# One kernel, several regroupings: order of TensorE's and GpSimd's waits, last batch's residual sum in PSUM

### What is the reference?

```python
x = x + 0.5 * moe(layernorm(x))
x = x + ssm(layernorm(x))
x = x + 0.5 * moe(layernorm(x))

def moe(inputs):                      # top-1, 160 places for each expert
    logits = tokens @ gate_w
    probs = softmax(logits); expert_idx = argmax(probs)
    mask1 = one_hot(expert_idx, E)
    pos = cumsum(mask1, axis=0) - 1   # over all tokens, in order
    sec_mask = mask1[:, :, None] * one_hot(pos, CAP)[:, None, :]
    expert_input = einsum('tec,td->ecd', sec_mask, tokens)
    h = relu(einsum('ecd,edf->ecf', expert_input, w1))
    expert_output = einsum('ecf,efd->ecd', h, w2)
    return einsum('tec,ecd->td', probs[:, :, None] * sec_mask, expert_output)

def ssm(u):                           # h = W h + B u, W an orthogonal circulant matrix given by its FFT
    Bu = einsum('bsd,nd->bsn', u, B_w)
    hs = scan(h -> ifft(lambdas * fft(h)).real + bu_t)
    return einsum('sbn,dn->bsd', hs, C_w) + D * u
```

### What does the change do?

`hot_parts` cuts the codes of the first layer into four parts in place of two. In `slots`, the gate products (`l`) stand elsewhere among TensorE's steps, the first two ahead of `d0`, and VectorE's step `l0` stands ahead of `d2`. Eight more filler products (`keep_warm`) run ahead of the first `place`. The gate products of the input take batches 4 and 5 ahead of `turn_logits(0)`. GpSimd waits for `indexed` last. Half of batch 1 is normalised by VectorE, as half of batch 0 was. At the recurrence's end, TensorE runs `within_pairs(LAST)` ahead of the early logits, and `within_rest` and `read_out` ahead of `rank(1, 1)`; `add_rows` is new and adds x1 to the last batch's output in PSUM by products with the identity; ScalarE copies the sum out. VectorE's `add_back` of the batch before the last moves behind `encode_place(1, 1)`, and its store goes last. The products of `keep_warm(14)` write another bank.

```diff
         def hot_parts(n, k):
             t0, t1 = (b * TB for b in PIECES[n][k])
-            return [(t0, (t0 + t1) // 2), ((t0 + t1) // 2, t1)]
+            cuts = 4 if n == 0 else 2
+            return [(t0 + (t1 - t0) * i // cuts, t0 + (t1 - t0) * (i + 1) // cuts) for i in range(cuts)]
         def parts_before(n, k):
             return sum(len(hot_parts(m, j)) for m in range(2) for j in range(len(PIECES[m])) if (m, j) < (n, k))
...
         uT_ps, uT_sb, v_ps, vq_sb, va_r, vb_r, z_r = (sem(n) for n in ("uT_ps", "uT_sb", "v_ps", "vq_sb", "va_r",
                                                                        "vb_r", "z_r"))
         first_table, first_ps, u_half = sem("first_table"), sem("first_ps"), sem("u_half")
+        x2_ps, x2_last = sem("x2_ps"), sem("x2_last")
         zc_r, zs_r, state_r, lag_ps, y_ps, y_read, x2_r = (sem(n) for n in ("zc_r", "zs_r", "state_r", "lag_ps",
                                                                             "y_ps", "y_read", "x2_r"))
...
-        pe_steps = steps("i0 x1 i1 x2 u0 i2 d0 i3 u1 i4 l0 l1 u2 i5 d1 i6 i7 l2 l3 l4 l5 u3 i8 i9 d2 l6 l7 l8 l9 "
+        pe_steps = steps("i0 x1 i1 x2 u0 i2 l0 l1 d0 i3 u1 i4 u2 i5 d1 i6 l2 l3 i7 l4 l5 u3 i8 l6 l7 i9 l8 l9 d2 "
                          "u4 o0 o1 d3 u5 o2 o3 d4 o4 u6 o5 d5 u7 o6 d6 o7 d7 o8 o9")
-        dve_steps = steps("i0 i1 i2 i3 i4 d0 i5 i6 i7 i8 d1 i9 d2 l0 f0 o0 o1 d3 p5 "
+        dve_steps = steps("i0 i1 i2 i3 i4 d0 i5 i6 i7 i8 d1 i9 l0 d2 f0 o0 o1 d3 p5 "
                           "o2 o3 d4 p6 o4 o5 d5 o6 d6 o7 d7 o8 o9")
         act_steps = steps("i0 i1 u0 i2 i3 u1 i4 u2 i5 i6 i7 u3 i8 i9 g0 e0 u4 u5 u6 u7")
...
             sp.wait_ge(d_scatter, 16 * NS)
             for b in range(NB):
                 sp.dma_start(x1[:, b * TB:(b + 1) * TB, :], tiles(x1_dram, b)).then_inc(d_x1[b], 16)
-            for b in range(NB):
-                sp.wait_ge(x2_r, b + 1)
+            for b in list(range(LAST - 1)) + [LAST, LAST - 1]:
+                if b == LAST:
+                    sp.wait_ge(x2_last, 1)
+                else:
+                    sp.wait_ge(x2_r, b + 1)
                 sp.dma_start(tiles(out_rows, b), x2[:, b * TB:(b + 1) * TB, :]).then_inc(d_out, 16)
             sp.wait_ge(d_out, 16 * NB)
             sp.wait_ge(d_scatter, 16 * NS * 2)
...
             nc.gpsimd.tensor_copy(tab0[:, PITCH:PITCH + E], gate_c[:, 0:E]).then_inc(gate_parts, 1)
             def gather(n):
-                pool.wait_ge(indexed, n + 1)
                 pool.wait_ge(pool_set, 3)
                 if n == 1:
+                    pool.wait_ge(row_sb, NS)
                     pool.wait_ge(d_out, 16 * NB)
-                    pool.wait_ge(row_sb, NS)
+                pool.wait_ge(indexed, n + 1)
                 for j in range(NS):
                     pool.indirect_dma_start(xg[:, j, :], None, (x_rows, out_rows)[n],
                                             bass.IndirectOffsetOnAxis(ap=tok[:, j:j + 1], axis=0),
...
                 act.wait_ge(snb_r, b + 1)
                 if b >= 2:
                     act.wait_ge(uT_ps, b - 1)
-                for c in range(TB // 2 if b == 0 else TB):
+                for c in range(TB // 2 if b < 2 else TB):
                     ins = nc.scalar.activation(u[:, b % 2, c, :], x1[:, b * TB + c, :], ACT.Identity,
                                                bias=snb[:, b % 2, c:c + 1], scale=srs[:, b % 2, c:c + 1])
                 ins.then_inc(u_r, 1)
...
                     turned_part(i + 1)
                 if i + 2 < NB:
                     normalise(i + 2)
+            act.wait_ge(x2_ps, 1)
+            nc.scalar.copy(x2[:, LAST * TB:NT, :].rearrange("p (h r) d -> p h r d", h=2), y_of(LAST)[:, :, :, 0:D])\
+                .then_inc(x2_last, 1)
             slots(1)
         @block.vector
...
                 dve.wait_ge(ssd_r, b + 1)
                 if b >= 2:
                     dve.wait_ge(u_r, b - 1)
+                if 2 <= b < 4:
+                    dve.wait_ge(u_half, b - 1)
                 link(V.reciprocal(srs[:, b % 2, :], ssd[:, b % 4, :]))
                 V.scalar_tensor_tensor(snb[:, b % 2, :], smv[:, b % 2, :, 0], -1.0, srs[:, b % 2, :],
                                        ALU.mult, ALU.mult).then_inc(snb_r, 1)
...
                                      ssd[:, LAST % 4, :].unsqueeze(2).broadcast_to([P, TB, E]), ALU.mult))
                 V.tensor_tensor(lgs[:, LAST * TB:NT, :], first[:, 0, :, :], lgu[:, :, :], ALU.add).then_inc(y_read, 1)
-            def normalise_half():
-
-                dve.wait_ge(snb_r, 1)
+            def normalise_half(b):
+
+                dve.wait_ge(snb_r, b + 1)
                 for c in range(TB // 2, TB):
-                    ins = V.tensor_scalar(u[:, 0, c, :], x1[:, c, :], srs[:, 0, c:c + 1], snb[:, 0, c:c + 1],
+                    ins = V.tensor_scalar(u[:, b, c, :], x1[:, b * TB + c, :], srs[:, b, c:c + 1], snb[:, b, c:c + 1],
                                           ALU.mult, ALU.add)
                 ins.then_inc(u_half, 1)
             stats(0)
             shift(0)
-            normalise_half()
+            normalise_half(0)
             stats(1)
             shift(1)
+            normalise_half(1)
             for i in range(NB):
                 turn_back(i)
                 if i + 2 < NB:
                     stats(i + 2)
                 carry(i)
                 turn_forth(i)
+                if 1 <= i < LAST:
+                    add_back(i - 1)
                 if i >= 1:
-                    add_back(i - 1)
                     gate_back(i - 1)
                 if i + 2 < NB:
                     shift(i + 2)
...
             number(1, 1)
             encode(1, 1)
             encode_place(1, 1)
-            add_back(LAST)
+            add_back(LAST - 1)
             index(1)
             slots(1)
...
                 pe.wait_ge(d_par, 16)
                 M(bank[5][:, E:E + 1], sines[0:P // 2, :], par[:, :], start=True, stop=True).then_inc(omega_ps, 1)
-            def gate_turned(k):
-
-
-                for j, b in enumerate(range(*TURNED[k])):
+            def gate_turned(b0, b1):
+
+
+                for b in range(b0, b1):
+                    k, j = divmod(b, NB // 2)
                     if b == 1:
                         omega()
                     pe.wait_ge(d_xt[b], 16)
                     ins = M(bank[2 + k][j * Q:(j + 1) * Q, :], gate_c[:, :], xt[:, b * SEQ:(b + 1) * SEQ],
                             start=True, stop=True)
-                ins.then_inc(lgT_ps, 1)
+                    if b + 1 == TURNED[k][1]:
+                        ins.then_inc(lgT_ps, 1)
             def turn_logits(k):
                 rows = (TURNED[k][1] - TURNED[k][0]) * Q
...
                         nc.tensor.transpose(bank[2 + i % 2][:, 0:P], eoT[:, i * P:(i + 1) * P], ident)\
                             .then_inc(row_ps, 1)
-            gate_turned(0)
+            gate_turned(0, NB // 2 + 2)
             turn_logits(0)
-            gate_turned(1)
+            gate_turned(NB // 2 + 2, NB)
             turn_logits(1)
             pe.wait_ge(d_cw, 16)
...
             center_w1(0, 2)
             rank(0, 0)
             center_w1(2, E // 2)
+            pe.wait_ge(gg_sb, 1)
+            keep_warm(8, 4)
             place(0, 0)
             center_w1(E // 2, E)
             keep_warm(4, 4)
...
             def turn_u(b):
                 pe.wait_ge(u_r, b + 1)
-                if b == 0:
-                    pe.wait_ge(u_half, 1)
+                if b < 2:
+                    pe.wait_ge(u_half, b + 1)
                 if b >= 1:
                     pe.wait_ge(uT_sb, b)
                 for c in range(TB):
...
                             gt[:, 2 * h:2 * h + 2, :].rearrange("p r c -> p (r c)"), start=False, stop=True,
                             skip_group_check=True)
                 ins.then_inc(y_ps, 1)
+
+            def add_rows(b):
+
+                pe.wait_ge(d_x1[b], 16)
+                for h in range(2):
+                    ins = M(y_of(b)[:, h, :, 0:D], ident, x1[:, b * TB + 2 * h:b * TB + 2 * h + 2, :], start=False,
+                            stop=True, skip_group_check=True)
+                ins.then_inc(x2_ps, 1)
             def gates_within(b):
...
                 within_rest(i)
             group_sums(LAST)
             read_out(LAST - 1)
+            within_pairs(LAST)
             gates_within(LAST)
             gates_carried(LAST)
-            within_pairs(LAST)
-            rank(1, 1)
             within_rest(LAST)
             read_out(LAST)
+            add_rows(LAST)
+            rank(1, 1)
             place(1, 0)
             place(1, 1)
-            keep_warm(14, 0)
+            keep_warm(14, 4)
             slots(1)
```

### Where does the old version spend its time?

How to read it: one execution, slowest core, us unless ns; L and a number is a source line. 1 busy time by engine, 2 the same in 40 slices (tenths; PEclk the granted TensorE clock), 3 DMA queues, 4 the chain that set the end, 5 groups by cost and what they waited for, 6 DMA issues and landing times.

```text
span 156.2 us, 2495 instructions
## 1 busy us (share of the span) xinstructions
PE 133.1 (85%) x769; PEld 103.1 (66%) x772; DVE 88.7 (57%) x381; ACT 57.0 (37%) x142; POOL 54.4 (35%) x87
## 2 busy tenths in 40 slices
PE   5877869989999877778999999978799989999810
PEld 2325365469999852357877887867585479999700
DVE  1277786954376321638977798998942243454220
ACT  2513501445554223275575546520000035643200
POOL 3530002777007775003121212211001777017770
PEclk9999975899999999999999999997595699999985
DMA  4999996121001112940011101111010111001110
GB/s 116 295 367 378 386 541 290 47 54 48 19 0 38 52 52 63 355 157 2 0 67 67 71 28 39 69 67 67 4 67 1 50 50 47 20 4 52 50 50 17
DMA packets 11308, 16.21 MB, mean 104 GB/s; under 512 B 1664, under 2 KB 6272, under 8 KB 11264
## 3 DMA queue, kind: packets, MB, share of 16 engines
q1 hardware_dynamic: 9504, 13.11, 23.8%
q0 software_dynamic: 1280, 2.62, 5.7%
q10 hardware_dynamic: 512, 0.33, 0.7%
HBM read 12.65 MB, written 5.51 MB: 116 GB/s over the span
## 4 chain that ended last, share of the span: by engine, by line
PE 53%; DVE 14%; DMA 8%; issue 7%; ACT 6%; POOL 5%; SPq 4%; POOLq 1%; DVEq 0%
PE pair L951 12%; PE pair L962 10%; PE pair L851 5%; PE pair L893 5%; PE pair L920 5%; DMA w1s<-w 4%; ACT u L461 4%; SPq L265 3%; PE pair L940 2%; PE pair L1027 2%; DVE sstat L729 2%; PE pair L1049 2%; PE pair L1051 2%; DMA x<-x_scratch 2%; PE pair L1018 2%
## 5 line engine op out<-in xcount | busy, mean ns | idle before, releaser
L851 PE MATMUL pair<-warm_in,ones_bf 128*128 128x512 bf16 x59 | 18.3, 461 | 4.0 <-DMA x<-x_scratch 2.0
L962 PE MATMUL pair<-hT,w2s 128*128 128x160 f32 x128 | 20.2, 301 | 0.9 <-ACT hT L409 0.9
L951 PE MATMUL pair<-xcT,w1s 128*128 128x160 f32 x128 | 20.7, 305 | 0.0
L409 ACT ACTIVATE hT<-pair 128x320 f32<-128x320 f32 x32 | 13.7, 436 | 15.3 <-PE pair L951 13.8
L962 PEld LDWEIGHTS pair<-hT,w2s 128*128 128x128 f32 x128 | 17.8, 190 | 1.4 <-issue 0.7
L951 PEld LDWEIGHTS pair<-xcT,w1s 128*128 128x128 f32 x128 | 18.0, 190 | 0.8 <-ACT xcT L401 0.8
L321 POOL DMA_INDIRECT xg<-x,tok x10 | 10.2, 1024 | 20.0 <-DVE tok L663 17.3
L321 POOL DMA_INDIRECT xg<-out,tok x10 | 10.1, 1010 | 16.6 <-DVE tok L663 13.9
L851 PEld LDWEIGHTS pair<-warm_in,ones_bf 128*128 128x128 bf16 x62 | 6.9, 116 | 12.6 <-issue 5.0
L670 DVE BATCH_NORM_STATS2 gstat<-xg 128x6 f32<-128x128 f32 x20 | 5.8, 291 | 14.9 <-DMA xg<-out,tok 10.2
L401 ACT COPY xcT<-pair 128x128 f32<-128x128 f32 x20 | 4.9, 266 | 25.2 <-PE pair L935 25.1
(11 more groups left out here) (178 smaller groups left out, 241.4 us busy)
## 6 DMA issues: line engine op xcount, KB each, us to landing
xt<-x_turned SPq DMA_DIRECT2D x8, 256.0 KB, 6.0
w1s<-w SPq DMA_DIRECT2D x2, 1024.0 KB, 7.1
w2s<-w SPq DMA_DIRECT2D x8, 256.0 KB, 7.0
x<-x_scratch SPq DMA_DIRECT2D x8, 256.0 KB, 5.3
out<-x SPq DMA_DIRECT2D x8, 256.0 KB, 2.0
ce<-const_early ACTq DMA_DIRECT2D x1, 318.0 KB, 4.5
cl<-const_late SPq DMA_DIRECT2D x1, 256.0 KB, 4.9
xg<-x,tok POOLq DMA_INDIRECT x10, 2.6
```

The source lines that it names most:

```text
L409: nc.scalar.activation(hT[:, e % 2, half * HC:(half + 1) * HC, :], bank[4 + half][:, 0:HC * CAP] .rearrange("p (c s) -> p c s", c=HC), ACT ...
L851: M(bank[to][:, :], ones_bf[:, :], warm_in[:, :], start=True, stop=True)
L951: ins = M(bank[4 + half][:, c * CAP:(c + 1) * CAP], w1s[:, i, ch * P:(ch + 1) * P], xcT[:, i * CAP:(i + 1) * CAP], start=True, stop=True)
L962: ins = M(bank[6 + i % 2][:, 0:CAP], w2s[:, i, c, :], hT[:, i % 2, c, :], start=(c == 0), stop=(c == FC - 1))
```

### How long did it take before?

| | before |
|---|---|
| time, median of 3 runs | 158.37 us (158.27 to 158.63) |
| time of the profiled execution | 158.07 us |
| its span in the trace | 156.2 us |
| mean granted clock of TensorE | 0.919 |
| PE busy | 133.1 us (85%) |
| DVE busy | 88.7 us (57%) |
| ACT busy | 57.0 us (37%) |
| POOL busy | 54.4 us (35%) |

### Did it help?

New time over old: 0.9728, so faster.

| | before | after |
|---|---|---|
| time, median | 158.37 us (3 runs), 158.5 us (4 runs) | 154.0 us (4 runs, 153.81 to 155.39) |
| time after / before | | 0.9728, 95% interval 0.9661 to 0.9794 |
| time of the profiled execution | 158.07 us | 155.39 us |
| its span | 156.2 us | 153.2 us |
| mean granted clock of TensorE | 0.919 | 0.956 |

What follows compares the result with a forecast made beforehand. TensorE was taken to set the time at the recurrence's end, waiting for VectorE's ranks with output still owed. Gains summed to 4.9 us, kept as 4.6, giving 153.8 us, range 152.4 to 156.6.

Steps and rivals of the forecast that it cites:

- The step that carries it: Recurrence's end: output ahead of the rank, half the slot products under VectorE's numbering; slot table's end 3.3 us earlier.
- The step that could have turned it: Recurrence's end: output, read-out and identity products take about 3.1 us at full clock, ending near 110.3.
- The case that I named for a slower kernel: Recurrence's end: TensorE's clock stays at half, output takes over 6 us, rank slips to 113.5; about 159.0 us; slower 0.06.
- The postponed sum: Behind the recurrence's end: its store lands around 116.8, just behind the indices, and may keep back a few tenths.
- Half of batch 1's normalising on VectorE: Recurrence's start: halving ScalarE's 1.65 us for batch 1 brings the recurrence forward by 0.7 us.
- The moved gate products: Both mixture layers: two gate products fill the 0.51 us wait for the first hidden tile, about 0.3 us each.
- earlier codes: First layer: four code parts let the first slot products start 0.3 us earlier.
- The extra filler: Filler products ahead of the first slot products: should just fit; adds 1.7 us if the clock stays at half.
- the cut: Whole kernel: the summed gain of 4.9 us was lowered to 4.6 us for the forecast.

### Why was the prediction right?

**The outcome and the main cause.** I forecast 153.8 us from 158.37 us, and 154.0 us was measured, a ratio of 0.9728 (interval 0.9661 to 0.9794). The main cause is the order of TensorE's work at the recurrence's end: the products that need nothing from VectorE now run ahead of the rank, the first products that wait for VectorE's marks of the last tokens, and at full clock. Applied alone to the kernel before, the new order there, with the sum in PSUM and the store order that belong to it, took 154.67 us against 158.73 us (ratio 0.9772, interval 0.971 to 0.9834). And the changed kernel with nothing but the rank of the second piece put back ahead of the last batch's output took 158.25 us in the median of ten, the same as before (ratio 0.9997, interval 0.9959 to 1.0036); the six shorter of the ten had a median of 157.7 us, which leaves 0.6 us of the gain. In the traces the way from the early logits to the slot table is 11.61 us before, 8.43 us after and 12.09 us with the rank put back.

**The step that carries it: work that needs nothing from VectorE goes ahead of the wait for VectorE.** I reckoned on the time axis of the kernel before that the output would be done near 110.3 us, VectorE's ranks near 110.2, half of the slot products under VectorE's numbering, and the slot table at 115.2 instead of 118.5 us, 3.3 us earlier. Measured: the rank starts at 110.56, the second half of the slot products at 113.67, the table ends at 115.6. The trace after runs 0.28 us late against that axis at the last product of the early logits (107.22 against 106.94), and with that taken off the rank stands at 110.28 and the table's end at 115.3. The table ends 2.9 us earlier as the traces stand and 3.18 us earlier by the stretch from the early logits, for 3.3 us forecast. In the kernel with the rank put back TensorE stands idle for 2.93 us at the rank and then runs all 32 slot products in one block of 3.70 us, of which none is hidden behind VectorE. The way from the early logits to the slot table is 3.66 us longer there than in the changed kernel. About 1.7 us of that is the clock, which fell to 0.50 in the output (its fourteen products took 4.79 us instead of 3.10), and 2.0 us the order itself.

**The step that could have turned it: the clock.** The output fits ahead of the rank only at full clock. The sum took the full clock for granted and named its fall as the risk; it did not say that the pairs, the first products of the last batch's output, would be what keeps it when they move into the gap ahead of the early logits. That they did was more than the sum had reasoned for. With them there the granted clock was 1.00 from 103 to 112 us, in this trace and in the three others with the pairs in the gap and the output ahead of the rank, where before it fell to 0.50 near 107 us after gaps of 0.85 and 0.41 us. With the pairs back behind the early logits the kernel took 156.31 us (154.66 to 156.89), and two of their products took 1.21 us instead of 0.64; with four filler products in the gaps and the pairs still late it took 154.79 us, and two took 0.72 us. So about 1.7 us of the 2.7 us that this move is worth in the traces is the clock, and 1.0 us the order. The case that I named for a slower kernel was the clock at half through the whole output ahead of the rank, with 159.0 us. With the late pairs the clock did fall there (its mean was 0.53 from 106 to 109 us), but it was back by 110 us and the kernel was still faster than before; a fall through the whole output came in no trace, so that size stays untested. The Trainium skill, "TensorE: Matmul & The Clock Gate", section "What's actually happening", has activity release the gate and lists the return to 1.2 GHz under idle time; the four filler products with which the full clock stayed agree with this. The trace before differs in part: in its slot products from 115 to 118 us the engine is busy 3.00 us of 3 and the granted clock of that stretch is 0.89, 0.50 behind it. The measurement decides: a row of back-to-back products was no safeguard here.

**What the rest of the sum was worth.**
- The postponed sum, whose store the gathers wait for, was to keep back a few tenths, which the sum of the terms left out: the store landed at 116.56 us against the 116.8 forecast, within 0.01 us of the indices' end, and the index to the first gather took 1.88 us instead of 1.75, 0.13 us. Here the sum in PSUM has its use: with both last sums on VectorE that stretch was 2.53 us, 0.65 us longer. It keeps one sum out of the last store's way, and no more.
- Half of batch 1's normalising on VectorE was to give 0.7 us. It gave 0.38 us: the stretch from the first statistics to the early logits is 43.45 us in both kernels without it and 43.05 to 43.07 us in the six with it. This term was mis-sized. ScalarE's 1.65 us did become 0.88 us, but behind them stands ScalarE's copy of batch 0's group sums, on which VectorE's scan waits, and in the changed kernel that copy waits another 0.33 us for TensorE's products of those sums. It starts 6.44 us behind the first statistics before (69.93 against 63.49) and 5.98 us after (70.13 against 64.15), 0.46 us earlier and not 0.7.
- The moved gate products were to give 0.3 us in each mixture layer. In the second, the stretch from the first gather to the last scatter went from 31.38 to 31.14 us, 0.24 us; in the kernel that kept the old steps it stayed 31.38, and in the five others with the new ones it was 31.06 to 31.18.
- The first layer (0.3 us of gate products, 0.3 us of earlier codes) can't be read as a whole from one pair of traces. Up to the first statistics the six executions with the new code took 62.45 to 64.15 us, the profiled one after being the longest, and the two with the old code 63.11 and 63.49 us; the means, 62.93 and 63.30 us, differ by 0.4 us, which is less than the spread. Two parts of it are steadier. From the rank to the slot products it is 4.10 us with two code parts and 3.84 to 3.86 us with four, 0.25 us for 0.3 forecast. From the centering products' end to the first statistics it is 0.3 us less than with the old steps, in the five traces in which the clock had fallen.
- The extra filler "should just fit": it did, as the slot products start 3.84 us behind the rank without it and 3.85 to 3.86 us with it, and it brought nothing that the times show. Without it the kernel took 154.21 us, with it 154.0 us.

The terms measured in the traces, 3.18 + 0.38 + 0.24 - 0.13 = 3.67 us, and 0.25 + 0.3 us in the first layer, sum to 4.2 us, and the medians differ by 4.4 us; the spread of the times is too wide to ask for more. The forecast sum was 4.9 us, cut to 4.6 for doubt. The 0.3 us by which the recurrence's start was overstated is the largest part of its surplus, and the cut, for which the prediction gave no reason, is what brought the number so near: that closeness is luck.

**What stays open.** The clock's fall behind the slot products comes at different points of the same code in different executions (the centering products took 3.79, 5.24 and 6.67 us), so a gain or loss of some tenths in the first layer can't be put down to one edit by the runs made here. Whether the first layer's 0.5 us reaches the end is open too: with the recurrence's end alone the kernel took 154.67 us, 0.7 us more than with the whole change, and the 0.38 and 0.24 us of the other two terms already fill that. The order of GpSimd's waits and the filler's other bank went along with the recurrence's end and were not tried by themselves.

### What carries over to other kernels?

Where an in-order engine waits for another one, list what stands behind the wait and needs nothing from it; here moving 3 us of such products ahead of the wait took the block of slot products apart and let half of it run under the other engine's work. Price such a move at both levels of TensorE's clock, and put real work into the short gaps ahead of it, as two gaps of 0.72 and 0.40 us here cost more through the clock (1.7 us) than by their own length. A sum moved to an idle engine is worth only what it keeps off the last wait (0.65 us), and it must not stand ahead of that wait itself.
